# Half-batch units, 32-row score tiles and wide softmax passes in three 8-channel attention layers

## The diff under test

The three narrow layers get a phase function of their own, `narrow_phase`. A unit is now half a batch: 8 heads, 8 units a turn. The scores of four heads come from a product whose contraction has 32 rows, and two such products fill two PSUM banks; the block-diagonal keys are therefore one 32-row block per four heads, and ScalarE writes them for the whole turn in four passes. The score tile and the transpose tile are two banks wide each, so the score tiles (two), the transpose tile (one), the head outputs and one shared bank fill PSUM. The softmax runs as wide passes over 8 heads: maximum, subtraction, one exponential without accumulation, a sum, a reciprocal, and the product with it in place. In att2 the position scores are added by VectorE, and GpSimd subtracts the maximum; in att3 and att4 VectorE subtracts it straight from PSUM. The value columns of the heads are laid out so that the sixteen head products of one batch accumulate to 128 compact rows: one copy and one output product per batch, where there were four. Turns run into each other without a stretch for projections at the end; counters are waited for by turn. Layer norms use bn_stats and bn_aggr, the norm's products of the inputs move to GpSimd, the first norm's scale and shift of att2 are folded into the copy of its transpose, and its residual into the second feed-forward product by an identity matrix.

```diff
+def back(u, lag, n=8):
+    return (0, u - lag) if u >= lag else (-1, u - lag + n)
+def every_turn(eng, turns, ends, body):
+    for t in range(-1, 4):
+        body(Turn(t, t, t % 2, turns))
+    with eng.Fori(0, (turns - 6) // 2) as i:
+        body(Turn(i * 2 + 4, 4, 0, turns))
+        body(Turn(i * 2 + 5, 5, 1, turns))
+    for t in range(turns - 2, turns + ends):
+        body(Turn(t, t, t % 2, turns))
...
+    UN = 2 * QUAD
+    HN = H // 2
+    GK = G * keys
+    T_LAG, O_LAG, EX = 3, 4, 4
...
+    wide = lambda n: ph.stack.enter_context(nc.psum_tensor(f"{name}_{n}", [P, 1024], F32))
+    psS = [wide("psS0"), wide("psS1")]
+    psT = wide("psT")
+    psO, psM = ph.psum("psO"), ph.psum("psM")
...
+            def lower(T, u):
+                if T.has(0) and pos is not None:
+                    sv = sc[:, u % 2, :].rearrange("p (h k) -> p h k", h=HN)
+                    wait(pool, found, T, 0, u + 1)
+                    nc.gpsimd.tensor_tensor(sv, sv, over(mx[:, u % 2, :], 2, keys), ALU.subtract).then_inc(lowered.sem, 1)
+            def normalise(T, d, u):
+                if T.has(d):
+                    ev = ex[:, u % EX, :].rearrange("p (h k) -> p h k", h=HN)
+                    wait(pool, summed, T, d, u + 1)
+                    nc.gpsimd.tensor_tensor(ev, ev, over(rc[:, u % 2, :], 2, keys), ALU.mult).then_inc(probs.sem, 1)
...
+                    if j == 5 and bo is not None and T.has(0):
+                        wait(pool, res_in, T, 0, 16)
+                        nc.gpsimd.tensor_tensor(x_res[:, T.par(0), :, :], x_res[:, T.par(0), :, :], over(bo[:], 1, QUAD),
+                                                ALU.add).then_inc(res_made.sem, 1)
...
+            def exponential(T, u):
+                if T.has(0):
+                    wait(act, lowered, T, 0, u + 1)
+                    wait(act, p_turned, T, 0, u + 1 - EX)
+                    nc.scalar.activation(ex[:, u % EX, :], sc[:, u % 2, :], ACT.Exp, scale=scale).then_inc(exped.sem, 1)
+            def copy_probs(T, d, u):
+                if T.has(d):
+                    wait(act, p_turned, T, d, u + 1)
+                    wait(act, headed, T, d, u - 1)
+                    nc.scalar.activation(pT[:, u % 2, :], psT[0:keys, :], ACT.Copy).then_inc(p_copied.sem, 1)
+            def copy_heads(T, d, u):
+                if T.has(d) and u % 2:
+                    b = u // 2
+                    wait(act, headed, T, d, u + 1)
+                    wait(act, woed, T, d, b - 1)
+                    nc.scalar.activation(oT[:, b % 2, :], psO[:, 0:P], ACT.Copy).then_inc(o_copied.sem, 1)
...
+            def spread_k(T, d):
+                if T.has(d):
+                    wait(act, ked, T, d, 1)
+                    wait(act, scored, T, d - 1, 0)
+                    for c in range(G):
+                        ins = nc.scalar.activation(k_bd[:, T.par(d), :, c, :], psM[:, 0:GK].rearrange("p (b k) -> p b k", b=QUAD),
+                                                   ACT.Identity, bias=bk_own[:, c:c + 1] if bk is not None else 0.0,
+                                                   scale=own[:, c:c + 1])
+                    ins.then_inc(k_copied.sem, 1)
...
+            def scores(T, u):
+                if T.has(0):
+                    b, p = u // 2, T.par(0)
+                    if u == 0:
+                        wait(pe, q_copied, T, 0, 1)
+                        wait(pe, k_copied, T, 0, 1)
+                    wait(pe, left, T, 0, u - 1)
+                    pe.sem_inc(apart_p, 1)
+                    for i in range(2):
+                        g = 2 * (u % 2) + i
+                        mm = pe.matmul(psS[u % 2][:, 512 * i:512 * i + GK], qT[32 * g:32 * g + 32, p, b * P:(b + 1) * P],
+                                       k_bd[32 * g:32 * g + 32, p, b, :, :], start=True, stop=True)
+                    mm.then_inc(scored.sem, 1)
+            def turn_probs(T, d, u):
+                if T.has(d):
+                    wait(pe, probs, T, d, u + 1)
+                    wait(pe, p_copied, T, d, u)
+                    for n in range(HN):
+                        mm = pe.transpose(psT[0:keys, n * P:(n + 1) * P], ex[:, u % EX, n * keys:(n + 1) * keys], ident[:])
+                    mm.then_inc(p_turned.sem, 1)
+            def heads(T, d, u):
+                if T.has(d):
+                    b, p = u // 2, T.par(d)
+                    if u == 0:
+                        wait(pe, v_copied, T, d, 1)
+                    if u % 2 == 0:
+                        wait(pe, o_copied, T, d, b)
+                    wait(pe, p_copied, T, d, u + 1)
+                    for n in range(HN):
+                        g, c = 2 * (u % 2) + n // G, n % G
+                        at = 512 * g + 32 * (4 * c + b)
+                        mm = pe.matmul(psO[32 * c:32 * c + 32, 0:P], v_sb[:, p, :, :].rearrange("k g x -> k (g x)")[:, at:at + 32],
+                                       pT[:, u % 2, n * P:(n + 1) * P], start=(g == 0), stop=(g == G - 1))
+                    mm.then_inc(headed.sem, 1)
+            def out_product(T, d, b):
+                if T.has(d):
+                    wait(pe, o_copied, T, d, b + 1)
+                    bank_free(pe, T, f"wo{b}")
+                    pe.matmul(psM[:, 0:P], oT[:, b % 2, :], wo[:], start=True, stop=True).then_inc(woed.sem, 1)
...
+            def ff_out(T, d):
+                if T.has(d):
+                    wait(pe, ffn_act, T, d, 1)
+                    bank_free(pe, T, "out")
+                    for b in range(QUAD):
+                        for f in range(FF):
+                            pe.matmul(psM[:, b * P:(b + 1) * P], u_sb[:, f, b * P:(b + 1) * P], w2[:, f, :],
+                                      start=(f == 0), stop=False)
+                        mm = pe.matmul(psM[:, b * P:(b + 1) * P], yT[:, T.par(d), b * P:(b + 1) * P], ident[:],
+                                       start=False, stop=True)
+                    mm.then_inc(ffn2.sem, 1)
+            def body(T):
+                for j in range(UN):
+                    scores(T, j)
+                    turn_probs(T, *back(j, T_LAG))
+                    if j == 0:
+                        out_product(T, -1, 1)
+                    if j == 1:
+                        values(T, 0)
+                    if j == 2:
+                        out_product(T, -1, 2)
+                    if j == 3:
+                        turn_ctx(T, 1)
+                    if j == 4:
+                        out_product(T, -1, 3)
+                    if j == 5:
+                        turn_x(T, 1)
+                    if j == 6:
+                        out_product(T, 0, 0)
+                    if j == 7:
+                        queries(T, 1)
+                    heads(T, *back(j, O_LAG))
+                    if post and j < FF:
+                        hidden(T, -2, j)
+                    if post and j == 5:
+                        ff_out(T, -2)
+                    if j == 6:
+                        the_keys(T, 1)
+                    if post and j == 7:
+                        turn_y(T, -1)
...
+            def largest(T, u):
+                if T.has(0):
+                    b, s = u // 2, u % 2
+                    S = psS[s][:].rearrange("p (i x) -> p i x", i=2)[:, :, 0:GK].rearrange("p i (c k) -> p i c k", c=G)
+                    m = mx[:, s, :].rearrange("p (i c) -> p i c", i=2)
+                    wait(dve, scored, T, 0, u + 1)
+                    if pos is None:
+                        v.reduce_max(m, S, AX_X).then_inc(found.sem, 1)
+                    else:
+                        pv = p_sb[:, b, :].rearrange("p (n j) -> p n j", n=H)[:, HN * s:HN * (s + 1), 0:S2].rearrange(
+                            "p (i c) k -> p i c k", i=2)
+                        wait(dve, exped, T, 0, u - 1)
+                        wait(dve, pos_in[b], T, 0, 16)
+                        v.tensor_tensor(sc[:, s, :].rearrange("p (i c k) -> p i c k", i=2, c=G), S, pv, ALU.add
+                                        ).then_inc(added.sem, 1)
+            def subtract(T, u):
+                if T.has(0):
+                    s = u % 2
+                    S = psS[s][:].rearrange("p (i x) -> p i x", i=2)[:, :, 0:GK].rearrange("p i (c k) -> p i c k", c=G)
+                    sv = sc[:, s, :].rearrange("p (i c k) -> p i c k", i=2, c=G)
+                    m = mx[:, s, :].rearrange("p (i c) -> p i c", i=2)
+                    if pos is None:
+                        wait(dve, found, T, 0, u + 1)
+                        wait(dve, exped, T, 0, u - 1)
+                        v.tensor_tensor(sv, S, over(m, 3, keys), ALU.subtract).then_inc(lowered.sem, 1)
+                    else:
+                        wait(dve, added, T, 0, u + 1)
+                        v.reduce_max(m, sv, AX_X).then_inc(found.sem, 1)
+            def total(T, d, u):
+                if T.has(d):
+                    wait(dve, exped, T, d, u + 1)
```

(83 more changed lines are left out.)

449 lines of the change are left out of this document (added).

## What the kernel has to compute

```python
# layer 2 ("att2"), 77 keys
content = einsum('bqhe,bkhe->bhqk', q_head + r_w_bias, k_head)
attn = softmax((content + pos_shift) * scale)            # scale = 8 ** -0.5
ctx = einsum('bhqk,bkhe->bqhe', attn, v_head)
h = layer_norm(q + einsum('bqhe,hed->bqd', ctx, w_o), ln1_g, ln1_b)
y = gelu(h @ ffn_w1 + ffn_b1) @ ffn_w2 + ffn_b2          # tanh form
x = layer_norm(h + y, ln2_g, ln2_b)
# layer 3: "att3" (128 keys, of x itself), then "att4" (77 keys, of the context)
q = ln(x); x = x + mha(q, q, sa_...)
x = x + mha(ln(x), ln(ctx), ca_...)
# mha: scores = q k^T / sqrt(8); softmax; times v; out_w, out_b
x = moe(x)                                               # untouched
```

## Where the time went without the edit

| what | before |
|---|---|
| median of three runs | 6044.76 us (6040.11 to 6047.27) |
| span of the profiled execution | 6042.5 us |
| TensorE busy over the span | 5222.6 us (86%) |
| ScalarE busy | 3757.2 us (62%) |
| VectorE busy | 3023.5 us (50%) |
| GpSimd busy | 2387.5 us (40%) |
| att2, from its first weight load | 2647.11 us |
| att3 | 3698.68 us |
| att4 | 4424.46 us |
| the experts, from their identity matrix | 5104.8 us |

### Profiler output for the unedited kernel

The page is one execution under the profiler, slowest core; times in us unless marked ns, Lnnn a source line. Parts: engine busy times, 40 slices in busy tenths (PEclk is TensorE's granted clock), DMA queues, the critical chain, the costliest instruction groups (busy, mean ns, idle before and its releaser), DMA issues. The chain is left out here.

```text
span 6042.5 us, 121907 instructions
## 1 busy us (share of the span) xinstructions
PE 5222.6 (86%) x33010; PEld 3505.6 (58%) x33010; DVE 3023.5 (50%) x7605; ACT 3757.2 (62%) x14586; POOL 2387.5 (40%) x2617
## 2 busy tenths in 40 slices
PE   8788888887899999877787776888878887999999
PEld 4465666665566666445555553444445555777777
DVE  5455555554333333555565564656556555333333
ACT  1366666665687787236666665888867886444444
POOL 0366666665222222023443443777755554000000
PEclk9999999998999999997777777999989998999999
DMA  5511111110100000561111110000000001000000
GB/s 178 178 46 47 43 47 47 45 44 28 30 19 17 14 19 14 171 187 51 54 58 51 54 55 15 19 17 19 16 27 22 25 22 50 7 10 9 9 10 7
DMA packets 245875, 269.07 MB, mean 45 GB/s; under 512 B 46336, under 2 KB 210368, under 8 KB 245440
## 3 DMA queue, kind: packets, MB, share of 16 engines
q1 hardware_dynamic: 225216, 258.78, 14.1%
q10 hardware_dynamic: 20480, 8.40, 0.5%
HBM read 160.15 MB, written 106.97 MB: 44 GB/s over the span
## 5 line engine op out<-in xcount | busy, mean ns | idle before, releaser
L448 POOL TENSOR_TENSOR att_pr<-att_ex,att_rc 128x308 f32<-128x308 f32 (+1 forms) x1280 | 1077.7, 842 | 1859.5 <-DVE att_rc L929 1847.5
L711 PE MATMUL att_psS<-att_k_bd,att_qT 128*128 128x154 f32 (+2 forms) x3584 | 1064.4, 406 | 215.1 <-ACT att_ex L549 146.2
L549 ACT ACTIVATE att_ex<-att_psS,att_mx 128x77 f32<-128x77 f32 (+1 forms) x3072 | 1013.3, 365 | 296.6 <-DVE att_mx L923 295.6
L549 ACT ACTIVATE att_ex<-att_sc,att_mx 128x77 f32<-128x77 f32 x2048 | 709.3, 351 | 419.2 <-DVE att_mx L923 417.3
L722 PE MATMUL att_psT<-att_ident,att_pr 128*77 128x128 f32 (+1 forms) x5120 | 823.6, 286 | 149.6 <-POOL att_pr L448 149.4
L722 PEld LDWEIGHTS att_psT<-att_ident,att_pr 128*77 128x77 f32 (+1 forms) x5120 | 673.0, 155 | 450.6 <-POOL att_pr L448 192.6
L557 ACT ACTIVATE att_pT<-att_psT 77x512 f32<-77x512 f32 (+1 forms) x1280 | 775.6, 606 | 202.6 <-PE att_psT L722 198.7
L711 PEld LDWEIGHTS att_psS<-att_k_bd,att_qT 128*128 128x128 f32 x3584 | 571.8, 203 | 382.1 <-ACT att_ex L549 178.8
L753 PE MATMUL att_psA<-att_wo,att_oT 128*128 128x128 f32 x3584 | 770.7, 322 | 0.0
L921 DVE TENSOR_REDUCE att_mx<-att_psS 128x4 f32<-128x308 f32 (+1 forms) x768 | 421.3, 549 | 619.3 <-PE att_psS L711 556.6
L549 ACT ACTIVATION_READ_ACCUMULATOR att_ex<-att_psS,att_mx 128x1 f32 x3072 | 709.8, 232 | 0.0
(11 more groups left out here) (178 smaller groups left out, 7359.4 us busy)
## 6 DMA issues: line engine op xcount, KB each, us to landing
shifted_scores<-pos_stage SPq DMA_DIRECT2D x256, 312.0 KB, 4.1
att_p_sb<-shifted_scores SPq DMA_DIRECT2D x128, 623.5 KB, 3.9
att_x_raw<-x SPq DMA_DIRECT2D x64, 256.0 KB, 2.9
att_x_res<-x SPq DMA_DIRECT2D x64, 256.0 KB, 2.8
x<-att_h SPq DMA_DIRECT2D x48, 256.0 KB, 2.7
x<-att_x_new SPq DMA_DIRECT2D x32, 256.0 KB, 2.4
att_kvT<-in_ctxT SPq DMA_DIRECT2D x48, 154.0 KB
pos_xi<-in_x ACTq DMA_DIRECT2D x128, 32.0 KB, 3.7
```

Of the source, the lines that this page charges most:

```text
L448: nc.gpsimd.tensor_tensor(pr[:, i % NB, :].rearrange("p (h k) -> p h k", h=G), ex[:, i % NB, :].rearrange("p (h k) -> p h k", h=G), over(r ...
L549: ins = nc.scalar.activation(ex[:, i % NB, hs], psS[i % 2][:, hs] if pos is None else sc[:, i % NB, hs], ACT.Exp, bias=mx[:, i % NB, c:c + ...
L711: mm = pe.matmul(psS[i % 2][:, j * W:(j + 1) * W], qT[:, m, b * P:(b + 1) * P], k_bd[:, m, b, :] if big else k_bd[:, b % 2, G * g:G * (g + ...
```

## On the chip

Change in run time: -6.8%.

The kernel takes 5630.67 us (median of four runs, 5628.55 to 5639.91) against 6043.12 us before (also four runs, the three of the table before and one more): the ratio is 0.9318, with a 95% interval from 0.9305 to 0.9331, 412 us less. The profiled execution has a span of 5629.4 us.

A forecast was written before the change was run, and what follows sets the result against it. TensorE was taken to set the pace, with waits mixed in, ScalarE second. Turns of 46, 39 and 36 us, sixteen each, plus about 120 us give 2,056 against 2,458, 400 less: 5,640 us, range 5,450 to 5,800.

The forecast's parts named there:

- The three layers were put at 2,056 us: att2, att3, att4: sixteen turns each give 1,936 us, plus about 120 for filling and draining, against 2,458 before.
- something that holds up the first scores: GpSimd's 1.33 us key spreads, said to hold up the first scores, become four ScalarE passes; no time saving stated.
- TensorE sets the pace, and the output products that go are worth 7 us a turn.: Changed layers: TensorE paces, with waits mixed in; twelve of sixteen output products go, 7 us a turn.
- A busy share of 47.5 in 60 us at a mean clock of 0.78: att2 before: TensorE's busy time and granted clock, between its 1.2 and 2.4 GHz levels, cited with its setting the pace.
- ScalarE's exponentials go: 35 us of busy time a turn.: att2: exponentials and accumulator reads, about 35 us a turn, are replaced by eight wide exponentials of some 0.75 us.
- Three wide VectorE passes, 29 us a turn, so att3 takes 39 us a turn.: VectorE: 1024-wide passes of 1.2 us, three per unit, eight units, 29 us; att3 was taken at 39 a turn.
- its share of 40 for filling: att3's part of the about 120 us allowed for filling and draining in the three layers.
- About 4.3 us a unit in att2, 46 us a turn.: att2: maximum, GpSimd subtraction, exponential and sum run serially, about 4.3 us a unit, plus the GELU: 46 us.
- 16 turns of 36 us with 40, 616 us: att4: 36 us a turn for sixteen turns, with its part of the 120 us for filling and draining.
- Slower only if the passes starve TensorE.: Slower case, chance 0.04: VectorE passes and waits stretch units past 6.5 us, TensorE stays at 1.2 GHz; about 6,130 us.
- the 120 us for filling and draining: Changed layers: about 120 us added to the 1,936 us of their turns, giving 2,056.

## Afterwards

### Why the time was right, and which of its reasons were not

The forecast was 5,640 us and the kernel took 5,631. The three layers were put at 2,056 us and took 2,042. The sum was right and the reasons only in part: the time of each turn was put close, but three of the things that were said to shorten it cost little or nothing when they were put back.

**The main cause.** The largest single cause that the runs show is GpSimd's writing of the block-diagonal keys, which the change takes off GpSimd altogether (10.4, 15.5 and 9.7 us a turn in the three layers) and gives to four ScalarE passes a turn. With most of it left out and nothing else changed, the kernel before took 5,886 us against 6,054, 169 of the 412 us. Much of this seems to go through VectorE: with the same instructions its busy time fell by 62, 78 and 48 us in the three layers, and the layers fell by 62, 65 and 43; one norm pass of 512 columns went from 2.34 to 0.69 us. With most of VectorE's layer norms left out as well, the kernel before took 5,736 us against 6,048. So 312 us, three quarters of the gain, can be had with its old units and old exponentials. But the change does not leave the norms out: their instructions on VectorE go from 6.8 to 2.4 and from 9.0 to 4.4 us a turn in att3 and att4, and in att2, where that run gained most from them (101 of 152 us by the layers' times), only from 13.6 to 11.9, in shorter pieces. What made the larger part of att2's 280 us is therefore not shown, and neither the key writing nor the old norms were put back into the new kernel. The forecast named the key writing as something that holds up the first scores, and gave it no price and no way through VectorE; it has no term for the norms.

**The overlap of the turns** is a condition of the new kernel. With the same work, but each turn's trailing transposes, head products, sums and copies run at its own end, it took 5,996 us: 365 of the 412 us were lost, 7.6 us in each of 48 turns. That is not a way back to the kernel before, which also let its turns overlap: its longest pause between two score products of a turn was 5.4 us in att3 and 5.2 in att4, against 10.4 and 7.3 after the change and 12.1 and 11.3 with the turns drained. How much of the 412 us the overlap brought is therefore not shown. The forecast has no term for it, only a time of the whole turn.

**"TensorE sets the pace, and the output products that go are worth 7 us a turn."** This step failed for the output products, and, in the new att2, for TensorE as a whole. With every output product issued four times, the kernel took 5,653 us, 22 us more over 48 turns. With score products over 128 rows put back, which cost TensorE 22.5 us more in every 300 us of att2, att2 took 772 us in place of 771, and the kernel 5,693, with 34 us more in att3 and 20 in att4. A busy share of 47.5 in 60 us at a mean clock of 0.78 is no sign of a bound: given more work in the new att2, TensorE's mean clock rises (0.97 against 0.87) and the layer's time stays. In att3 the forecast may have been nearer to the kernel before, where TensorE was 95% busy at full clock once the key writing and the norms were out; that was not tried.

**"ScalarE's exponentials go: 35 us of busy time a turn."** The work went, and together with the wide sum that VectorE took on for it, it was worth nothing. With one exponential per head put back and the wide sum left out, the kernel took 5,614 us, against 5,631; the two were not parted. ScalarE was second in busy time and waited for VectorE's maximum in the units (46.4 us of idle time ahead of the exponentials in 200 us of att2). The 35 us was also too large as a term: the activation and the accumulator read overlap, and the next exponential started every 0.345 us, so 64 of them take 22 us.

**"Three wide VectorE passes, 29 us a turn, so att3 takes 39 us a turn."** The size held: 1.22, 1.21 and 1.21 us for 1,024 columns. The result did not, since att3 took 695 us and the forecast with 16 turns of 39 us and its share of 40 for filling is 664. What was missed is an order: GpSimd normalises a unit, for which it waits, before it takes the root and the norm of the next turn's rows, and TensorE reaches their transpose first. It waits 5.3 us a turn in att3 and 3.8 in att4, and behind the wait its clock is at 0.50, for 16 us in one of the turns of att3. With the root and the norm put first, att3 fell from 695 to 623 us, att4 from 575 to 461, and the kernel to 5,455.

**"About 4.3 us a unit in att2, 46 us a turn."** The layer took 771 us, and 16 turns of 46 with 40 us is 776. The size held, though eight units of 4.3 us leave 11.6 for a GELU that takes 4.5 with its two table loads. In the trace the score products of att2 start 3.4 to 6.4 us apart, and once in a turn 11 to 13 us pass. In such a pause TensorE waits 2.4 us for a copy behind the GELU and works 6.7 us on the second feed-forward product; the kernel before has a pause of 12.2 us there. That the serial loop of maximum, subtraction on GpSimd, exponential and sum sets the rest was not tried alone; that TensorE's score products do not is shown.

**att4.** It was put at 16 turns of 36 us with 40, 616 us, and took 575. This error of 41 us and att3's of 31 the other way cancelled, which is why the total came within 10 us: that part was luck. No run shows which of att4's terms was too large.

**"Slower only if the passes starve TensorE."** The way was real, as far as the starving: TensorE's mean clock in att3 fell from 0.96 to 0.80. It cost part of the gain and not all of it. The sum of this case left out the 120 us for filling and draining that the main sum has: 48 turns of 53 us with them give 6,250 us, not 6,130.

### What to carry to other kernels

Look at a restructured pipeline's boundaries first: take the engines' timeline across one turn's end, and ask what each in-order engine does between the last unit of one turn and the first of the next. Putting back what was taken off a busy engine is a quick test of whether its share meant anything; here three of the visible savings were worth 0%, 0.3% and 0.8%, the first of them as a trade of ScalarE's work for VectorE's. Work on an engine off the path can lengthen another engine's instructions: compare their mean times with and without it, as with the norm pass of 2.34 and 0.69 us. Work for the next turn belongs, on an in-order engine, ahead of a wait for the current unit once its inputs are there: that order alone was worth 175 us.

### What the runs showed of the hardware

- Two score products of 32 rows each, in different row groups, overlap: the four records of a unit (512 columns) took 1.13 us at full clock, while the experts' 512-column products took 464.2 us for 1,024 records, 0.453 us each or 1.8 us for four. The Trainium skill (TensorEngine Tiling, "Key Properties") says that different tiles can run their products in parallel; the trace agrees, with a factor of 1.6.
- TensorE's mean clock can rise when it gets more work, with no loss of time: 0.87 to 0.97 in att2 with the 128-row products.
- VectorE's operation on a 128x128 tile with two tensors in SBUF took 1.04 and 1.29 us on average in att2 (the scale and shift of the last norm), against 0.25 us for one of the same size with one tensor in PSUM. GpSimd's passes run beside them. In att3 of the kernel before, a norm pass of 512 columns with both inputs in SBUF took 2.34 us on average, and 0.69 with most of GpSimd's key writing left out. The Trainium skill (GPSIMD Engine Reference, "Specifications") says that GpSimd shares its SBUF interfaces with VectorE and that instructions with two SBUF inputs contend. The trace agrees:

```profile
L1727 DVE SCALAR_TENSOR_TENSOR att_x_new<-att_z,att_z_st,att_rows 128x128 f32<-128x128 f32 x25 | 32.2, 1287 | 0.0
...
L1718 DVE SCALAR_TENSOR_TENSOR att_z<-att_z,att_z_st,att_rows 128x128 f32<-128x128 f32 x26 | 27.1, 1043 | 0.0
...
L1672 DVE TENSOR_TENSOR att_h<-att_psM,att_x_res 128x128 f32<-128x128 f32 x26 | 6.5, 251 | 4.5 <-PE att_psM L1502 4.5
```
